# Gram matrix computed by its upper block rows with the rest transposed in, and an earlier second layernorm for the first graph

**Profile.** How to read it: one execution, slowest core, us unless ns; L and a number is a source line. 1 busy time by engine, 2 the same in 40 slices (tenths; PEclk the granted TensorE clock), 3 DMA queues, 4 the chain that set the end, 5 groups by cost and what they waited for, 6 DMA issues and landing times.

```text
span 809.4 us, 11770 instructions
## 1 busy us (share of the span) xinstructions
PE 752.9 (93%) x3712; PEld 618.0 (76%) x3712; DVE 564.1 (70%) x1284; ACT 509.6 (63%) x1273; POOL 578.3 (71%) x452
## 2 busy tenths in 40 slices
PE   4958779999899999999999999999989999999997
PEld 3746668887678788888687788888777878888885
DVE  5746556778878666586968775676887966666663
ACT  6743546576785666577767554667678556565562
POOL 1206378893846888897474979988383888889986
PEclk9978999999999999999999999999999999999999
DMA  9980300004453360001643542000454320000001
GB/s 342 326 325 1 130 1 1 1 2 155 161 178 104 104 235 1 1 0 57 210 150 107 181 139 95 1 1 1 159 206 131 108 101 27 0 1 2 1 1 52
DMA packets 34254, 76.91 MB, mean 95 GB/s; under 512 B 1296, under 2 KB 17680, under 8 KB 34192
## 3 DMA queue, kind: packets, MB, share of 16 engines
q1 hardware_dynamic: 34192, 76.16, 27.2%
HBM read 71.96 MB, written 4.19 MB: 94 GB/s over the span
## 4 chain that ended last, share of the span: by engine, by line
PE 68%; DVE 13%; ACT 10%; issue 5%; POOL 3%; DMA 1%; POOLq 0%; ACTq 0%; DVEq 0%
PE gram L370 24%; PE ysum L392 21%; PE ysum L401 11%; PE stage L417 8%; PE stage L419 4%; DVE ew L475 3%; POOL mov_lo L760 2%; ACT mov_hi L638 2%; ACT squares L722 2%; ACT val L656 2%; DVE stage L553 2%; ACT h_sb L656 1%; DVE bn L492 1%; DVE mov_lo L484 1%; DVE pair L508 1%
## 5 line engine op out<-in xcount | busy, mean ns | idle before, releaser
L760 POOL TENSOR_TENSOR mov_lo<-ew,mov_hi 128x512 fp32r<-128x512 f32 x384 | 489.4, 1310 | 175.4 <-ACT mov_hi L638 155.4
L475 DVE SCALAR_TENSOR_TENSOR ew<-gram,rnorm,adjt_sb 128x512 f32<-128x512 f32 x384 | 268.2, 743 | 128.6 <-PE gram L370 110.4
L638 ACT ACTIVATE mov_hi<-ew 128x512 fp32r<-128x512 f32 x384 | 224.7, 629 | 177.2 <-DVE ew L475 117.0
L392 PE MATMUL ysum<-mov_hi,sta_hi 128*128 128x512 f32 x512 | 174.1, 411 | 11.8 <-POOL sta_lo L772 6.5
L392 PE MATMUL ysum<-mov_hi,sta_lo 128*128 128x512 f32 x512 | 164.4, 392 | 0.0
L401 PE MATMUL ysum<-mov_lo,sta_hi 128*128 128x512 f32 x512 | 159.0, 393 | 2.0 <-DVE mov_lo L484 1.3
L370 PE MATMUL gram<-ht_lo,ht_hi 128*128 128x512 f32 x384 | 126.7, 391 | 0.0
L370 PE MATMUL gram<-ht_hi,ht_lo 128*128 128x512 f32 x384 | 123.5, 393 | 1.8 <-DVE ew L475 1.7
L370 PE MATMUL gram<-ht_hi 128*128 128x512 f32 x384 | 122.8, 391 | 0.0
L392 PEld LDWEIGHTS ysum<-mov_hi,sta_hi 128*128 128x128 f32 x512 | 91.1, 190 | 36.7 <-issue 23.9
L401 PEld LDWEIGHTS ysum<-mov_lo,sta_hi 128*128 128x128 f32 x512 | 95.5, 188 | 28.4 <-POOL mov_lo L760 4.5
(11 more groups left out here) (43 smaller groups left out, 623.4 us busy)
## 6 DMA issues: line engine op xcount, KB each, us to landing
adj_sb<-in_adj SPq DMA_DIRECT2D x32, 1024.0 KB, 5.3
adjt_sb<-in_adj_t SPq DMA_DIRECT2D x32, 1024.0 KB, 4.9
x_sb<-in_x SPq DMA_DIRECT2D x8, 512.0 KB, 6.2
out<-x_sb SPq DMA_DIRECT2D x8, 512.0 KB, 3.2
cst<-in_consts SPq DMA_DIRECT2D x1, 640.0 KB, 5.1
```

The costliest lines, as they stand in the source:

```text
L392: mm = nc.tensor.matmul(ysum[:, part], sta[:, q * P:(q + 1) * P], mov_hi[:, s % RING_HI, part], start=(q == 0 and sta is hi), stop=False)
L475: nc.vector.scalar_tensor_tensor(out=ew[:, c % RING_EW, cols], in0=gram[:, c % 2, cols], scalar=rnorm[plan.cos_index[f, g] % 4][:, q:q + 1 ...
L638: nc.scalar.activation(mov_hi[:, s % RING_HI, cols], ew[:, c % RING_EW, cols], ACT.Copy)\
L760: nc.gpsimd.tensor_tensor(mov_lo[:, s % RING_LO, cols], ew[:, c % RING_EW, cols], mov_hi[:, s % RING_HI, cols].bitcast(F32), ALU.subtract)\
```

**Old kernel.**

| what | value |
|---|---|
| time, median of 3 runs | 820.14 us (815.98 to 823.96) |
| profiled execution: own time | 811.21 us |
| profiled execution: span | 809.4 us |
| TensorE matmul (PE) busy | 752.9 us, 93% |
| TensorE weight load (PEld) busy | 618.0 us, 76% |
| VectorE (DVE) busy | 564.1 us, 70% |
| ScalarE (ACT) busy | 509.6 us, 63% |
| GpSimd (POOL) busy | 578.3 us, 71% |
| chain that ended last | PE 68%, DVE 13%, ACT 10%, issue 5%, POOL 3% |

**Task.**

```python
h = relu(layernorm(x))
degree = adj.sum(-1)[:, :, None]
nb = einsum('bid,bij->bjd', h, adj) / degree
x = x + relu(concat([h, nb], -1) @ W.T + b)             # layer 0 of a graph: f = 0
h = relu(layernorm(x))
for l, (W, b) in enumerate(three_layers):               # convolutions f = 1, 2, 3
    h = h @ W + b
    nh = h / max(norm(h), 1e-12)
    cos = einsum('bij,bkj->bik', nh, nh)                # the gram matrix, 1024 x 1024
    h = einsum('bpq,bqc->bpc', adj * cos, h)
    if l < 2: h = relu(h)
x = x + h
```

**Change tried.** The gram matrix of a graph is symmetric. Rows are taken in pairs; row q computes only the columns from 256 * (q // 2) on (`straight`). The columns left of these come from earlier rows: VectorE multiplies the part of a gram row right of its own pair by `adj` (`times_below`, into `mirror`), and TensorE transposes the 128 x 128 blocks of `mirror` into the PSUM row of the later block. There ScalarE applies the row's inverse norm while it makes `mov_hi`, and VectorE makes that part's `mov_lo` (`mirrored_low`) from PSUM; GpSimd makes `mov_lo` of the straight part alone. The adjacency buffer of a graph then holds, for each row, the straight columns of the transposed adjacency and the columns right of the pair of the adjacency itself: as many bytes as before, by two transfers for three of the four pairs. The ring of adjacency tiles for the sums goes from three pairs to four single tiles. For graph 0 the ticks behind its sum at which the steps of the second layernorm stand go from 2, 4, 6, 7, 8, 10 (`B_x1`, `B_bn`, `B_root`, `B_nrm`, `B_h`, `B_hT`) to 1, 2, 2, 2, 2, 3, and its product `E_e` stands at slot 1, behind the first sums.

```diff
 HI_AHEAD, LO_AHEAD, COS_AHEAD = 2, 1, 3
-RING_HI, RING_LO, RING_EW, ADJ_PAIRS = 3, 3, 3, 3
+RING_HI, RING_LO, RING_EW, RING_ADJ = 3, 3, 3, 4
 LN_EPS = 1e-5
...
         self.put("sta_lo", (0, g), max(self.later(s, 7), free), last)
-        self.put("E_take", g, self.later(s, 8))
-        self.put("E_e", g, self.later(s, 10))
-        self.put("E_bias", g, self.later(s, 11))
+        self.put("E_take", g, self.later(s, 8) if g else -1)
+        self.put("E_e", g, self.later(s, 10) if g else 1)
+        self.put("E_bias", g, self.later(s, 11) if g else 2)
 
...
         self.put("B_z", g, s)
-        self.put("B_x1", g, self.later(s, 2), last)
-        self.put("B_bn", g, self.later(s, 4), last)
-        self.put("B_root", g, self.later(s, 6), last)
-        self.put("B_nrm", g, self.later(s, 7), last)
-        self.put("B_h", g, self.later(s, 8), last)
-        self.put("B_hT", g, self.later(s, 10), last)
+        x1, bn, root, nrm, h, ht = (2, 4, 6, 7, 8, 10) if g else (1, 2, 2, 2, 2, 3)
+        self.put("B_x1", g, self.later(s, x1), last)
+        self.put("B_bn", g, self.later(s, bn), last)
+        self.put("B_root", g, self.later(s, root), last)
+        self.put("B_nrm", g, self.later(s, nrm), last)
+        self.put("B_h", g, self.later(s, h), last)
+        self.put("B_hT", g, self.later(s, ht), last)
         self.put("B_take", g, self.later(s, 11), last)
...
 
-        adj_sb = sb("adj_sb", [P, 2 * ADJ_PAIRS, N])
-        adjt_sb = [sb(f"adjt_sb{i}", [P, NT, N]) for i in range(2)]
+        adj_sb = sb("adj_sb", [P, RING_ADJ, N])
+        adjt_sb = [sb(f"adjt_sb{i}", [P, NT * N]) for i in range(2)]
+        mirror = sb("mirror", [P, 2 * N])
         ew = sb("ew", [P, RING_EW, N])
...
 
...
+        def straight(s):
+            return 2 * P * (s % NT // 2)
+        def two_ews(s):
+            return straight(s) == 0
...
+        def row_pair(j):
+            first = sum(2 * (14 - 4 * k) * P for k in range(j))
+            return first, (14 - 4 * j) * P, (8 - 2 * j) * P
+        def times(g, q):
+            first, size, own = row_pair(q // 2)
+            first += size * (q % 2)
+            return adjt_sb[g % 2][:, first:first + own], adjt_sb[g % 2][:, first + own:first + size]
+        def mirror_block(p, q):
+            return {0: q - 2, 1: q + 4, 2: q + 8, 3: q - 4 if q < 6 else q, 4: 2 + 6 * (q - 6),
+                    5: 3 + 6 * (q - 6)}[p]
+        def mirror_row(p):
+            if p < 2:
+                at = mirror[:, 6 * P * p:6 * P * (p + 1)]
+                return at.rearrange("p (r c) -> p r c", r=2)
+            if p == 2:
+                return mirror[:, 12 * P:16 * P].rearrange("p (r c) -> p r c", r=2)
+            runs = mirror[:, 0:12 * P].rearrange("p (r c) -> p r c", r=2)
+            return runs[:, :, {3: slice(0, 2 * P), 4: slice(2 * P, 3 * P), 5: slice(3 * P, 4 * P)}[p]]
 
...
                 loads.append((plan.at["E_bn", g] - 16, 0, "x", g, 0))
+                for j in range(NT):
+                    k = NT * plan.sums.index((0, g)) + j
+                    old = k - RING_ADJ
+                    free = -99 if old < 0 else NT * plan.pos[plan.sums[old // NT]] + old % NT + 1
+                    loads.append((max(free, NT * plan.pos[0, g] + j - 16), 1, "adj", g, j))
                 for j in range(NT // 2):
...
                    free = -99 if g < 2 else NT * plan.pos[3, g - 2] + 2 * j
-                    ready = (1, 1, 7, 11)[j] if g == 0 else NT * plan.pos[1, g] + 2 * j - (10 if g == 1 else 24)
+                    ready = (0, 1, 7, 11)[j] if g == 0 else NT * plan.pos[1, g] + 2 * j - (10 if g == 1 else 24)
                     loads.append((max(free, ready), 2, "adjt", g, j))
...
                 if what == "adj":
-                    k = NT // 2 * plan.sums.index((0, g)) + j
-                    if k >= ADJ_PAIRS:
-                        sp.wait_ge(lo_dve, 2 * (k - ADJ_PAIRS) + 2)
-                    ring = k % ADJ_PAIRS
-                    sp.dma_start(adj_sb[:, 2 * ring:2 * ring + 2, :], rows(adj, g)[:, 2 * j:2 * j + 2, :])\
-                        .then_inc(adj_in[ring], 16)
+                    k = NT * plan.sums.index((0, g)) + j
+                    if k >= RING_ADJ:
+                        old = k - RING_ADJ
+                        sp.wait_ge(lo_dve, dve_lows(NT * plan.pos[plan.sums[old // NT]] + old % NT) + 1)
+                    ring = k % RING_ADJ
+                    sp.dma_start(adj_sb[:, ring, :], rows(adj, g)[:, j, :]).then_inc(adj_in[ring], 16)
                 if what == "adjt":
                     if g > 1:
-                        sp.wait_ge(ew_done, 2 * cos_item(NT * plan.pos[3, g - 2] + 2 * j + 1) + 2)
-                    sp.dma_start(adjt_sb[g % 2][:, 2 * j:2 * j + 2, :], rows(adj_t, g)[:, 2 * j:2 * j + 2, :])\
+                        sp.wait_ge(ew_done, ews(cos_item(NT * plan.pos[3, g - 2] + 2 * j + 1) + 1))
+                    first, size, own = row_pair(j)
+                    pair_at = adjt_sb[g % 2][:, first:first + 2 * size].rearrange("p (t c) -> p t c", t=2)
+                    sp.dma_start(pair_at[:, :, :own], rows(adj_t, g)[:, 2 * j:2 * j + 2, N - own:])\
                         .then_inc(adjt_in[g % 2][j], 16)
+                    if own < size:
+                        if g > 1:
+                            sp.wait_ge(mirror_done, mirrors(cos_item(NT * plan.pos[3, g - 2] + 2 * j + 1)) + 1)
+                        sp.dma_start(pair_at[:, :, own:], rows(adj, g)[:, 2 * j:2 * j + 2, N - own + 2 * P:])\
+                            .then_inc(adjt_in[g % 2][j], 16)
                 if what == "out":
...
         def _(pe):
-            def cosines(s, portion=slice(0, 6)):
+            def cosines(s, portion=(0, 1)):
 
...
                 hi, lo = ht_hi[i], ht_lo[i]
-                if c >= 2 and portion.start == 0:
-                    pe.wait_ge(ew_done, 2 * c - 2)
+                if c >= 2 and 0 in portion:
+                    if two_ews(c - 2):
+                        pe.wait_ge(ew_done, ews(c - 1))
+                    else:
+                        pe.wait_ge(lo_dve, dve_lows(item_of(c - 2)) + 1)
                 cols = slice(q * P, (q + 1) * P)
                 products = [(lo, hi), (hi, lo), (hi, hi)]
+                halves = [h for h in range(2) if straight(s) < (h + 1) * HALF]
                 if q == 0:
-                    order = [(p, h) for h in range(2) for p in products]
+                    order = [(p, h) for h in halves for p in products]
                 else:
-                    order = [(p, h) for p in products for h in range(2)]
-                for (sta, mov), h in order[portion]:
+                    order = [(p, h) for p in products for h in halves]
+                middle = 3 if len(order) == 6 else 2
+                for n, ((sta, mov), h) in enumerate(order):
+                    if (0 if n < middle else 1) not in portion:
+                        continue
                     if q == 0 and (sta, mov) == products[0]:
                         pe.wait_ge(stage_read[h], stage_nth["tr", (f, g)] + 1)
-                    part = slice(h * HALF, (h + 1) * HALF)
+                    part = slice(max(h * HALF, straight(s)), (h + 1) * HALF)
                     mm = nc.tensor.matmul(gram[:, c % 2, part], sta[:, cols], mov[:, part],
                                           start=(sta is lo), stop=(sta is hi and mov is hi))
-                if portion.stop == 6:
+                if 1 in portion:
+                    if straight(s) > 0:
+                        pe.wait_ge(mirror_done, mirrors(c // NT * NT + straight(s) // P))
+                    for p in range(straight(s) // P):
+                        b = mirror_block(p, q)
+                        mm = nc.tensor.transpose(gram[:, c % 2, p * P:(p + 1) * P],
+                                                 mirror[:, b * P:(b + 1) * P], ident)
                     mm.then_inc(cos_done, 1)
...
                     if sta is hi:
-                        pe.wait_ge(hi_done, 2 * s + h + 1)
+                        whole = h == 1 or (is_cos(s) and 0 < straight(s) < HALF)
+                        pe.wait_ge(hi_done, 2 * s + (2 if whole else 1))
                     if q == 0 and sta is hi and p > 0:
...
                 for h in range(2):
-                    wait_low(pe, s, h)
+                    wait_low(pe, s, [h])
                     part = slice(h * HALF, (h + 1) * HALF)
...
                     if ahead:
-                        cosines(s + COS_AHEAD, slice(0, 3))
+                        cosines(s + COS_AHEAD, (0,))
                     sum_low(s)
                     if ahead:
-                        cosines(s + COS_AHEAD, slice(3, 6))
+                        cosines(s + COS_AHEAD, (1,))
                 elif ahead:
...
         def _(dve):
+            def times_below(s):
+                q, (f, g) = s % NT, phase(s)
+                src = gram[:, cos_item(s) % 2, straight(s) + 2 * P:]
```

(115 more changed lines are left out.)

**Predicted.** The prediction took TensorE, busy 93% of the span, to bound the kernel in the convolutions. It summed 820 - 13 (TensorE's saving left after waits) - 4 (head) = 803 us, range 778 to 830 us.

**Outcome.** Run time went up by 10.0%.

The changed kernel takes 901.36 us (median of 4 runs, 899.22 to 901.74), the kernel before, timed beside it, 818.06 us (814.85 to 823.96): a ratio of 1.100, 95% interval 1.093 to 1.107. It is 83 us slower, where 17 us faster had been forecast. The profiled executions have spans of 897.4 and 809.4 us, 88 us apart.

The account below looks back on a forecast made before the run.

Parts of the forecast that it names:

- TensorE has 41 us less to do: In the 24 convolution phases, fewer gram matmul columns, less the added transpositions, save TensorE 1.7 us a phase, 41 us in all.
- the 1.7 us less: TensorE's saving in each convolution phase: 5.5 us of gram matmuls removed, 1.4 and 2.4 us added.
- VectorE gets 100 us more work: In the convolution phases VectorE handles 11,264 columns instead of 8,192, adding 100 us, to about 664 us busy.
- about two thirds of the 41 us are lost in waits: VectorE's steps stop TensorE where they had slack, as gram buffers are freed later; 13 us of gain remain.
- 707 us of VectorE against 712 us of TensorE: Over the whole kernel, VectorE's work plus its waits for ScalarE come to as many us as TensorE's.
- The wait for ScalarE: In a phase's last two rows VectorE waits about 0.9 us for ScalarE to round 768 columns, 43 us in all.
- The way to the other side that was named: VectorE's waits for ScalarE and small steps add up to two more us per phase: about 835 us; slower by over 1%: 0.22.
- the earlier second layernorm of graph 0: At the head TensorE idles 8.74 us until this layernorm is done; moving it up should save about 4 us.
- GpSimd was relieved: GpSimd gets less work, but it did not bound the kernel; no saving was counted for it.

**Why the prediction was wrong.**

A phase is one convolution, or the neighbour sum, of one graph: eight slots, one for each block of 128 rows.

The cause of the loss: the change gave VectorE a new step, the remainder of the mirrored part of a gram row, and put it two slots ahead of the row's sum. There it needs the same slot's rounding by ScalarE, and, with three buffers for the remainders, the sum that TensorE is just making (`ysum`). An engine works through its program in order, so VectorE had no lead over the others any more, and in the phases in which ScalarE and VectorE also make a layernorm each engine stood still for the others in turn. With this one step moved one slot later, and all work left as it was, the kernel took 846.1 us where it had taken 901.4, and its span fell from 897.4 to 841.9 us: 55 of the 88 us over the old span. With only the wait for the buffers lifted (four in place of three, at the cost of a tile buffer elsewhere) the span fell by 23.6 us, with the sum phases 13 us longer. The waits show the same: VectorE waited 77.1 us for the sum and 67.7 us for ScalarE ahead of this step; with the step moved, the first is 7.7 us and the second 29.9 us. The Trainium skill's page "TensorE: Matmul & The Clock Gate" calls the queues of ScalarE, VectorE and GpSimd strict FIFO in the table at its head; the trace agrees, in that VectorE's `val` (its reading of a dense product, which TensorE had finished 5.3 us earlier), though it needed nothing of the rounding, started only behind the remainder that had waited 2.17 us for it.

Point by point:

- That TensorE has 41 us less to do: right as work, wrong as a gain. In the changed kernel products of 256 columns start 0.11 to 0.12 us apart and six transpositions take 0.58 us, as estimated:

```profile
328.14 0.28 PE L445 MATMUL gram<-ht_hi,ht_lo 128*128 128x256 f32 x1
328.25 0.28 PE L445 MATMUL gram<-ht_lo,ht_hi 128*128 128x256 f32 x1
328.37 0.28 PE L445 MATMUL gram<-ht_hi 128*128 128x256 f32 x1
328.49 0.82 PE L452 MATMUL gram<-cst,mirror 128*128 128x128 f32 x6
329.07 0.71 PE L474 MATMUL ysum<-mov_hi,sta_hi 128*128 128x512 f32 x2
```

  But of the convolution phases only the very last became shorter by as much as a microsecond (19.7 to 18.6 us). A convolution phase without layernorm steps takes 25.0 us where it took 24.7. Even with the remainder moved and cut to 64 columns it takes 24.1 us, 0.6 of the 1.7 us less that TensorE's work alone would give.
- That VectorE gets 100 us more work: it got 77 us (564.1 to 641.3 us busy); the products, the mirror and the remainders together went from 268.2 to 379.3 us, and the rest of the difference lies in its other steps and in how the recorded times overlap. This term was near enough.
- That about two thirds of the 41 us are lost in waits, which leaves 13: this is the step that failed. The waits, with the lower clock behind them and VectorE's work in their way, took back all 41 us, and the span grew by 88 us, of which only 9.3 lie in the sum phases. They were set by weighing sums of busy time, 707 us of VectorE against 712 us of TensorE, over the whole span; neither engine is full in the phases that lost (VectorE 20.7 of 33.1 us). What counts is at which slot of each program a wait stands and what stands behind it. The wait for ScalarE was seen, but priced at 0.9 us in two rows of a phase, 43 us in all, as if ScalarE were always free; it came to 67.7 us, since ScalarE is not free when a 3.19 us layernorm stands before the rounding. The wait for the ring of three remainder buffers, the longest of all with 77.1 us, was not seen, though it stands in the new step as a plain line.
- The way to the other side that was named, VectorE's waits for ScalarE and the small steps, is a part of what happened. It was sized at two microseconds more in every phase, with a time of 835 us; two in each of 24 phases are 48 us, so the sum had to be 851. Measured were 7.1 us in each of nine phases and 0.3 us in nine others.
- That the earlier second layernorm of graph 0, at the head of the kernel, saves about 4 us: it saves nothing that can be measured. With its new slots alone the kernel took 811.5 us beside 811.2 us; the first convolution of graph 0 ended 1.7 us earlier, and the next phase gave it back.
- GpSimd was relieved, as said (578.3 to 399.9 us busy); no run shows a gain from that.

What else the runs share out: the wait of TensorE's transpositions for the mirror is worth 8.7 us (their data and wait taken away, one run, span 888.7 us). VectorE's work on the remainder, or the time for which it holds the gram buffers, is worth another 23 us once the step is moved (cut to 64 columns, the span went from 841.9 to 818.7 us). The six sum phases behind the head lost 9.3 us in the changed kernel (21.5 us each where they took 20.0) and stay as long with the step moved (21.6 us each); with three single tile buffers in place of four, beside the four remainder buffers, they took 23.7 us. ScalarE's waits for the adjacency tiles' transfers rose from 3.1 us before to 14.9 us in the changed kernel. That the smaller ring of adjacency tiles is what made these phases longer is likely from that, but it was not tried by itself. How the 55 us divide between the wait for the sum and the wait for ScalarE is open: with the wait for the ring lifted, the wait for ScalarE grew from 67.7 to 86.6 us, and the run without the wait for ScalarE put 46 us of extra work on VectorE and can't be used for it.

Part of the loss is TensorE's clock; how much, no run parts from the waits. In the second convolution of graph 1, which took 33.1 us where it had taken 24.7, the granted clock is 0.90 of full speed, before the change it was 1.00: behind 3.03 us of TensorE's idle time the products of 512 columns started 0.43 us apart, the pace of the 1.2 GHz level, where they take 0.23 us at 2.4 GHz. With the step moved the same phase runs at 1.00 again:

```profile
162.00:186.70 24.70, 24.24 (x128) 19.61 (x126) 17.66 (x35) 18.63 (x51) 21.18 (x17) 1.00 0.01 1
171.00:204.10 33.10, 26.98 (x140) 21.62 (x140) 20.66 (x42) 19.47 (x52) 13.21 (x11) 0.90 0.00 1
163.10:189.20 26.10, 23.73 (x138) 18.83 (x136) 20.25 (x40) 19.02 (x51) 12.64 (x10) 1.00 0.00 1
```

The rows are the phase before the change, after it and with the step moved: the stretch and its length in us, the busy time of TensorE, its weight loads, VectorE, ScalarE and GpSimd with their instructions, then the granted clock. Over the whole run the mean granted clock was 0.986 before, 0.961 after the change and 0.978 with the step moved. The section "What's actually happening" of the Trainium skill's page "TensorE: Matmul & The Clock Gate" says that the throttled level is the default and activity releases it; the trace agrees in that the granted clock is 0.51 behind the idle time, while TensorE works from 182.2 to 188.5 us, and 1.00 behind that work, from 188.6 us on, with the products 0.23 us apart again.

**What to carry to other kernels.**

Work taken from the bound engine is a gain only if the engines that take it over keep their lead. For each new step, write down which wait stands before it, at how many slots ahead of its use, and what stands behind it in that engine's program; with the ring of three buffers here, a step two slots ahead already waits for the sum in progress and ties its engine to TensorE (77.1 us of waiting); one slot ahead it hardly does (7.7 us). A gram row that another engine must still read also holds its PSUM buffer until that reading: price the hold as well as the work.

**What was not expected of the hardware.**

VectorE was slowed by GpSimd when its step read two operands from SBUF. With the remainder computed from constants in SBUF (the run without the wait for ScalarE) its 256 columns took 989 ns on average. The six of them that met no work of GpSimd took 0.47 to 0.49 us, and the 42 that did took 0.80 us in the median and up to 2.17 us. With the gram row in PSUM as the first operand, as in the changed kernel, they took 0.48 us with GpSimd at work or not. Two rows of the timeline of the run with constants:

```profile
348.35 2.16 DVE L586 SCALAR_TENSOR_TENSOR mov_lo<-cst,rnorm 128x256 fp32r<-128x256 f32 x1 [1.56 <-PE ysum L484]
348.39 1.83 POOL L890 TENSOR_TENSOR mov_lo<-ew,mov_hi 128x768 fp32r<-128x768 f32 x1 [0.18 <-PE ysum L484]
```

VectorE's instruction ends 0.3 us after GpSimd's, whose own 1.83 us are its usual time for 768 columns. The Trainium skill's page "GPSIMD Engine Reference", section "Specifications", says that GpSimd's SBUF interfaces are shared with VectorE, with contention where VectorE has two SBUF inputs; the run agrees, with 0.80 us in the median against 0.48. A stand-in for a step has to keep its operands' memories, or it measures something else.
